# Residual loads, residual arithmetic and the last products of a Strassen linear layer put in another order

**Profile.** One profiled execution on the slowest core, in us unless ns is written; L12 is line 12 of the kernel. 1 busy time (PEld: TensorE's weight loads), 2 busy tenths in 40 slices (PEclk: granted clock), 3 DMA queues, 4 the chain that ended last, 5 costly groups with the idle time before them and its releaser, 6 DMA issues.

```text
span 475.7 us, 7034 instructions; the slowest of 8 cores (468.8 to 475.7 us)
## 1 busy us (share of the span) xinstructions
PE 437.6 (92%) x2184; PEld 207.5 (44%) x2184; DVE 323.3 (68%) x474; ACT 194.6 (41%) x181; POOL 203.5 (43%) x188
## 2 busy tenths in 40 slices
PE   0666889999999999499999999999999999999996
PEld 0643445554444444144444444444444444444442
DVE  2887677686635999998466666666665666676552
ACT  0587778747654132134424242333333333333000
POOL 0122212024050866851737374727373737385200
PEclk9857899999999999889999999999999999999999
DMA  7999999957999649459795979495959896947111
GB/s 170 318 284 308 302 338 301 294 209 224 277 298 311 243 130 340 159 175 313 226 333 177 323 211 329 166 332 197 328 181 300 264 286 207 342 168 284 49 45 44
DMA packets 36612, 116.37 MB, mean 245 GB/s; under 512 B 5088, under 2 KB 5088, under 8 KB 36576
## 3 DMA queue, kind: packets, MB, share of 16 engines
q1 hardware_dynamic: 23472, 84.43, 56.3%
q0 software_dynamic: 5760, 18.88, 12.6%
q10 hardware_dynamic: 7344, 12.62, 7.2%
HBM read 99.14 MB, written 16.78 MB: 244 GB/s over the span
## 4 chain that ended last, share of the span: by engine, by line
PE 71%; DMA 10%; DVEq 7%; DVE 6%; issue 2%; ACT 2%; SPq 1%; ACTq 0%
PE acc L745 57%; PE acc L725 11%; DMA early<-x 6%; DMA wr<-wpieces 4%; DVEq L473 3%; PE acc L696 2%; DVEq L589 2%; DVE h2T L497 1%; DVE stats L422 1%; ACT early L616 1%; DVE early L497 1%; DVE late L462 1%; PE acc L710 1%; ACT early L608 0%; ACT late L608 0%
## 5 line engine op out<-in xcount | busy, mean ns | idle before, releaser
L666 ACT ACTIVATE late<-wr,kk_sb 128x1024 bf16<-128x1024 f32 x48 | 53.1, 1142 | 96.6 <-PE acc L745 42.0
L666 ACT ACTIVATE early<-wr,kk_sb 128x1024 bf16<-128x1024 f32 x48 | 53.4, 1143 | 93.5 <-PE acc L745 49.0
L745 PE MATMUL acc<-h2T,early 128*128 128x512 bf16 x384 | 84.8, 379 | 0.0
L745 PE MATMUL acc<-h2T,late 128*128 128x512 bf16 x384 | 84.8, 379 | 0.0
L725 PE MATMUL acc<-early,h2T 128*128 128x512 bf16 x256 | 62.3, 396 | 3.7 <-ACT early L608 3.7
L745 PEld LDWEIGHTS acc<-h2T,early 128*128 128x128 bf16 x384 | 37.6, 98 | 45.3
L745 PEld LDWEIGHTS acc<-h2T,late 128*128 128x128 bf16 x384 | 37.6, 98 | 45.3
L725 PE MATMUL acc<-late,h2T 128*128 128x512 bf16 x256 | 57.0, 379 | 0.0
L531 DVE SCALAR_TENSOR_TENSOR late<-acc,late 128x512 f32<-128x512 f32 x48 | 33.2, 692 | 32.6 <-PE acc L745 29.6
L531 DVE SCALAR_TENSOR_TENSOR early<-acc,early 128x512 f32<-128x512 f32 x48 | 33.2, 692 | 31.7 <-PE acc L745 28.1
L327 POOL TENSOR_SCALAR early<-early,cf 128x1024 bf16<-128x1024 f32 x12 | 17.4, 1453 | 72.3 <-DVE cf L449 72.3
(11 more groups left out here) (58 smaller groups left out, 439.9 us busy)
## 6 DMA issues: line engine op xcount, KB each, us to landing
wr<-wpieces SPq DMA_DIRECT2D x128, 512.0 KB, 8.2
early<-x SPq DMA_DIRECT2D x24, 512.0 KB, 14.4
early<-xt POOLq DMA_DIRECT2D x24, 256.0 KB, 6.8
late<-xt POOLq DMA_DIRECT2D x24, 256.0 KB, 6.5
yt<-early ACTq DMA_DIRECT2D x24, 256.0 KB, 5.0
yt<-late ACTq DMA_DIRECT2D x24, 256.0 KB, 6.0
h2T<-x SPq DMA_DIRECT2D x8, 512.0 KB, 19.8
y<-late POOLq DMA_DIRECT2D x16, 256.0 KB, 8.2
```

What stands on the lines that cost most here:

```text
L666: scalar.activation(slot[b, j % 2][:, k * PW:(k + 1) * PW], wr[w % RING][:, :], AF.Tanh, bias=0.0, scale=kk[:, :]).then_inc(s_wt, 1)
L745: mm = tensor.matmul(acc[pbank[j, m]][:, :], slot[b, j % 2][:, k * 128:(k + 1) * 128], a[:, :, k * 128:(k + 1) * 128], start=(k == 0), sto ...
```

**Timings so far.**

| what | value |
|---|---|
| time, median of 3 runs | 477.51 us |
| profiled execution: time, span of the slowest core (core 3) | 477.31 us, 475.7 us |
| spans of the 8 cores | 468.8 to 475.7 us |
| TensorE (PE) matmul busy | 437.6 us, 92% |
| VectorE (DVE) busy | 323.3 us, 68% |
| GpSimd (POOL) busy | 203.5 us, 43% |
| ScalarE (ACT) busy | 194.6 us, 41% |
| chain that ended last | PE 71%, DMA 10%, DVEq 7%, DVE 6% |

**Task.**

```python
x = x + _L0_attn_ref(_layernorm(x))   # = x + 2*layernorm(x) here; x is (1, 8192, 4096) f32
# _L0_ffn_ref: y = einsum('bsi,oi->bso', h, aa*tanh(kk*weight)) + bias, h = layernorm(x)
x = x + _L0_ffn_ref(_layernorm(x), weight, bias, kk, aa)   # weight 4096x4096
```

**Change tried.** Four edits. In GpSimd's program the four loads of pair 0's quarters come ahead of `serve(7)` and the eight `load_res`; before, they came behind them. GpSimd waits for the fifth sum of `h2T` before it starts `residual(1, ...)`. The products of pair 11 run as M5 M3 M4 M2 M1 M6 M7; in the other pairs M1 stays last. VectorE's takes and ScalarE's last two stores of pair 11 follow that order.

```diff
 PRODUCTS = ["M5", "M3", "M4", "M2", "M6", "M7", "M1"]
+LAST_PRODUCTS = ["M5", "M3", "M4", "M2", "M1", "M6", "M7"]
...
+    order_of = [PRODUCTS] * (NP - 1) + [LAST_PRODUCTS]
...
-        for i in range(NT):
+        for i in range(NT - 1):
             serve(i)
-        for i in range(NT):
-            load_res(closed[i][0])
...
         for q in QUARTERS:
             load_xt(0, q)
+        serve(NT - 1)
+        for i in range(NT):
+            load_res(closed[i][0])
         gpsimd.wait_ge(s_rc, 4)
         for i, q in enumerate(QUARTERS):
             residual(0, q)
...
         for i in range(NT + EARLY, NG):
             serve(i)
+
+        gpsimd.wait_ge(s_sa, 5)
         for q in QUARTERS:
             residual(1, q)
...
-            take(j, "M6", [(1, 1, 1, True)])
             if j + 1 < NP:
+                take(j, "M6", [(1, 1, 1, True)])
                 sums(j + 1, ["S7", "D21"])
-            take(j, "M7", [(0, 0, 1, True)])
-            take(j, "M1", [(0, 0, 1, False), (1, 1, 1, False)])
+                take(j, "M7", [(0, 0, 1, True)])
+                take(j, "M1", [(0, 0, 1, False), (1, 1, 1, False)])
+            else:
+                take(j, "M1", [(0, 0, 1, False), (1, 1, 1, False)])
+                take(j, "M6", [(1, 1, 1, True)])
+                take(j, "M7", [(0, 0, 1, True)])
...
-        store(NP - 1, (0, 0), 11)
-        store(NP - 1, (1, 1), 12)
+        store(NP - 1, (1, 1), 11)
+        store(NP - 1, (0, 0), 12)
...
-            for m in PRODUCTS:
+            for m in order_of[j]:
```

More of the change, by code:

```diff
@@ L235, in build_nc @@
     pool = [(6, ("rc", 4)), (7, ("rc", 4))] + [(b, ("ev", n)) for b, n in free]
+    order_of = [PRODUCTS] * (NP - 1) + [LAST_PRODUCTS]
+    nth_product = {(j, m): len(PRODUCTS) * j + i + 1 for j in range(NP) for i, m in enumerate(order_of[j])}
     pbank, pfree = {}, {}
     for j in range(NP):
-        for m in PRODUCTS:
+        for m in order_of[j]:
             pbank[j, m], pfree[j, m] = pool.pop(0)
             pool.append((pbank[j, m], ("rd", READS * j + LEFT[m])))
-    nth_product = {(j, m): len(PRODUCTS) * j + i + 1 for j in range(NP) for i, m in enumerate(PRODUCTS)}
     W0 = NO * PPB
```

**Predicted.** The prediction took TensorE to bound the kernel from 199.2 us on, with one long hole just ahead. Gains of 3.8 + 2.3 + 0.8 + 0.7 = 7.6 us gave 469.9 us, range 466.8 to 473.2 us.

**Outcome.** The edit saved 1.2% of the run time.

The changed kernel takes 471.71 us (4 runs, 470.5 to 471.89) against 477.45 us, a ratio of 0.988 with a 95% interval of 0.9856 to 0.9904: 4.6 to 6.9 us faster. The profiled execution took 471.84 us, its slowest core (now core 1) spans 470.3 us, and the eight cores span 462.9 to 470.3 us.

What follows compares the result with a forecast made beforehand.

Steps and rivals of the forecast that it cites:

- The sum itself: VectorE's fifth sum of h, before M1 of the first pair: 4.9 us instead of 8.68, closing the hole by 3.8 us.
- The hole left over: TensorE's idle time before M1 of the first pair: from 6.30 us to about 2.5 us through the shorter sum.
- M1 at 4.2 us: First pair's M1, behind the hole: its slow matmuls shrink with the hole, from 6.49 us, a gain of 2.3 us.
- The early request: First pair's residual loads: their 13.77 us wait goes, bias rows still come at 147.8 us; counted as 0.8 us.
- The base moved behind the sum: GpSimd's second-pair base: starts about 5 us later, ends near 207 us, about when VectorE's first takes begin; little lost.
- the forecast's way to a slower kernel: Matmuls wait for PSUM banks at about 158 us, the late second base delays takes: 479 us; chance of slower 0.02.
- The end: Behind the last product: one addition of 0.75 us instead of two of 1.48 us, a gain of 0.7 us.

**Why the prediction was right, and which terms were off.**

The forecast was 469.9 us, in a range of 466.8 to 473.2, made of four gains; the kernel took 471.71 us. The main cause of the gain is that GpSimd no longer computes the second pair's base while VectorE makes the fifth sum of h. (The base is what GpSimd makes of the loaded residual, by a multiply and an add, before the products are added onto it.) With that wait as the only edit the kernel took 473.01 us against 477.19, a ratio of 0.9905 (0.9868 to 0.9942), and when four useless GpSimd multiplications were put beside the sum in the changed kernel, it went back to 474.84 us. A product here is 16 matmuls, the hole is TensorE's idle time before M1 of the first pair, which waits for that sum, and times of the slowest cores are those of core 3 before and core 1 after.

- **The sum itself, forecast at 3.8 us: right.** It went from 8.68 to 4.62 us, 4.06 us less, and its four additions now take the 1.22 us each that the same additions take elsewhere. With GpSimd busy on other data at that moment it was 7.83 us, so it is GpSimd's work at the same time, and not the sum's destination or the base's data, that made it long. This is what the Trainium skill, "SBUF — State Buffer", section "Who interferes with whom", says: a VectorE instruction with two inputs in SBUF contends with a GpSimd instruction that reads SBUF, and one with at most one SBUF input, outside VectorE's 2-port modes, does not. The traces agree on both: an addition of two `h2T` quarters took 2.28 us beside GpSimd and 1.22 us without, while VectorE's takes, one input of which is PSUM, took 0.74 us each beside GpSimd's base (at 195.71 us of the changed kernel), as they did at the end of the kernel before, where GpSimd was idle (1.48 us for two).
- **The hole left over, forecast at 2.5 us less 0.8 us, and M1 at 4.2 us: both too large.** The hole fell to 0.55 us on the slowest core and to a median of 0.21 us, and M1 to 3.61 us, the full speed. So all 2.88 us of slow matmuls came back, not 2.3. The forecast let the slow matmuls shrink in step with the hole; that step does not hold, since with the useless multiplications a core with a hole of 2.54 us also had M1 at 3.61 us. The hole closed by 5.75 us: 4.06 by the shorter sum and 1.7 because VectorE came sooner to it, counted from the first product (18.12 to 16.42 us on the slowest cores). Of that, 0.7 us is the wait's too: the base had begun before the sum and slowed VectorE's step ahead of it, the weight sum S1 of the first pair, before and after:

```profile
186.65 1.92 DVE L518 TENSOR_TENSOR early<-early 128x2048 bf16<-128x2048 bf16 x1
```

```profile
188.00 1.23 DVE L524 TENSOR_TENSOR early<-early 128x2048 bf16<-128x2048 bf16 x1
```

  The other 1.0 us stands already at the first product: VectorE began the last two weight sums of the first pair 0.88 us after it on the slowest core before (172.88 against 172.00 us) and 0.12 us ahead of it after (174.24 against 174.36). Where that comes from was not settled: without the wait the cores come to the fifth sum 15.7 to 18.5 us after the first product, with it 15.2 to 17.4, and with the useless multiplications, which start only at the sum, 15.2 to 19.1.
- **The early request, forecast at 0.8 us: no gain was measured.** Alone it gave a ratio of 0.9998 (0.9981 to 1.0014), which leaves room for 0.9 us at most, and the change without it gave 0.9884 against 0.988. The step that failed is that the forecast kept the bias rows, the other thing that the first pair's base waits for, at 147.8 us, where ScalarE's copy of them ended before. With the early request the 13.77 us wait for the residual became a wait of 10.69 us for this copy, which stands behind weight pieces that wait for DMA, and the copy itself came later: it began 25.4 us ahead of the first Strassen product on the slowest core before, and 21.6 us ahead of it after. The copy, before and after:

```profile
146.57 1.23 ACT L644 COPY early<-acc 128x512 f32<-128x512 f32 x2 [1.05 <-PE acc L710]
```

```profile
152.79 1.05 ACT L654 COPY early<-acc 128x512 f32<-128x512 f32 x2
```

  It is not one core's chance: by the medians over the cores, the copy began 25.4 us ahead of the first product in each of the four kernels that ask in the old order, and 20.3 to 22.5 us ahead in the three with the early request. The base itself began 17.3 to 20.2 us ahead in the former and 19.0 to 21.3 in the latter, so little of the earlier load was left to gain from. That the early loads hold up the weight pieces in the DMA queues would fit, but was not tested.
- **The base moved behind the sum, forecast to cost little ("little is lost there"): wrong by about 1.3 us.** The moved base, forecast to end near 207 us, ended at 209.97 us on the slowest core. It collides with the next thing that VectorE does on two SBUF inputs, the weight sums of the second pair. The rows before, with GpSimd still idle for the first pair of sums:

```profile
200.49 2.53 DVE L518 TENSOR_TENSOR late<-late 128x2048 bf16<-128x2048 bf16 x2
...
205.43 4.11 DVE L518 TENSOR_TENSOR late<-late 128x2048 bf16<-128x2048 bf16 x2
```

  and after:

```profile
197.10 4.51 DVE L524 TENSOR_TENSOR late<-late 128x2048 bf16<-128x2048 bf16 x2
...
204.01 3.42 DVE L524 TENSOR_TENSOR late<-late 128x2048 bf16<-128x2048 bf16 x2
```

  From the fifth sum's end to the last of these, VectorE took 10.74 us before (198.80 to 209.54) and 12.03 after (195.40 to 207.43). TensorE, for which the hole is nearly gone and M1 is faster, now waits 1.38 us for the last of them before M4 of the second pair; the forecast put the loss on the takes and missed that M4 needs this weight sum. The clock stayed at full speed behind this short hole: M4 took 3.61 us at a granted clock of 1.00. The other half of the forecast's way to a slower kernel, matmuls waiting for PSUM banks at about 158 us, did not happen: TensorE has no hole there.
- **The end, forecast at 0.7 us: right in the trace.** From the last matmul to the end took 3.45 us instead of 4.12. As the only edit it measured 0.9955 (0.9938 to 0.9972), more than that; the rest was not explained.

On the slowest cores, the time from the first Strassen product's start to the last matmul's end went from 299.58 to 292.49 us, 7.09 us less. Its parts make 7.25: 5.75 us of hole and 2.88 us of slow matmuls gone, 1.38 us of new hole added. With the 0.67 us at the end, the 7.09 become 7.76 us, beside the 7.6 of the forecast: by luck the terms that were too small and the ones that were wrong or missed nearly cancel. The span shrank by only 5.4 us, because the slowest core of the second profile began its first product 2.36 us later (174.36 against 172.00 us). That start scatters over cores and executions in every kernel: it was 173.8 us at the latest with the wait alone and 175.2 us with the old order of loads in an otherwise changed kernel, and with the early request as the only edit its median over the cores was 170.7 us against 171.9 before. So a late start needs no change, and nothing shows that the change causes one. The forecast took the prologue of one profiled core as given, and that core had the longest stretch of the eight. By the medians over the cores the stretch fell by 5.8 us (297.9 to 292.2) and the end by 0.7, 6.5 us in all, nearer to the 5.7 us by which the time fell.

**What to carry to other kernels.**

When a VectorE instruction takes nearly twice the time of its twins, look at what GpSimd does in those microseconds; if the slow one stands ahead of TensorE, let GpSimd wait, and then look for the next two-input operation that it will meet. A load asked for earlier pays only if its consumer waits for nothing else: look for the second condition of the consumer before counting the wait as gain, and ask whether the earlier load will delay it: here it came 3 to 5 us later, counted from the first Strassen product. Where the metric is the slowest of several cores, compare stretches core by core, since the start of the stage may scatter by more than the term you are after.

**What the runs showed of the hardware that was not expected.**

The size of a hole did not fix its price. With the useless multiplications put beside the sum, M1 took 5.30 us behind a hole of 3.12 us on core 6, and 3.61 us behind one of 3.08 on core 3:

```profile
198.34 5.30 PE L761 MATMUL acc<-late,early 128*128 128x512 bf16 x16 [3.12 <-DVEq L601]
```

```profile
195.13 3.61 PE L761 MATMUL acc<-late,early 128*128 128x512 bf16 x16 [3.08 <-DVEq L601]
```

Behind holes of 3.88 us M1 took 5.11 us on a core of the kernel before and 6.23 us on a core with the last order alone. Before the change the slow matmuls cost 1.5 to 2.9 us on top of the hole (M1 at 5.10 to 6.49 us instead of 3.61).
